# Folding the feed-forward weights' scale per output column into two f16 halves, with one VectorE operation for each output tile and a new order of work

## What was changed

The column scale is brought near a power of two, split into a high and a low f16 half, and multiplied into the ternary weights, which become `tern_hi` and `tern_lo`. The common power `w_up` is taken out again through the variance of the second statistics. The ternary product of each tile then takes four matmuls in place of two, and its output one `scalar_tensor_tensor` on VectorE in place of two operations. GpSimd adds x for no unit. The orders of all engines and of the loads are new; shown are those of the loads, of GpSimd, of VectorE and of the last part on ScalarE and TensorE. In the first part TensorE's and ScalarE's steps are interleaved anew as well, with the same steps in them.

```diff
@@ -44,7 +44,9 @@
 QUANT_MIN = 1e-5
 FLOOR = QUANT_MIN * 16.0 * LN_EPS ** 0.5
 UNITS = ((0, 0, 2), (0, 2, 2), (1, 0, 2), (1, 2, 1), (1, 3, 1))
-POOL_ADDS = (0, 1)
+POOL_ADDS = ()
+SCALED = (0, 1, 2, 3, 4)
+EXPONENT = 0x7F800000
...
+        level = [sb(f"level_{n}", [P, C], dt) for n, dt in (("full", F32), ("hi", F16), ("lo", F16))]
+        tern_hi = sb("tern_hi", [P, KC, C], F16)
+        tern_lo = sb("tern_lo", [P, KC, C], F16)
+        w_max, w_exp, w_up, w_up2 = (sb(n, [P, 1], F32) for n in ("w_max", "w_exp", "w_up", "w_up2"))
...
             load_wv()
             both_landed()
+            load_wf()
             load_x(1, 0)
-            load_wf()
             load_x(1, 1)
-            load_ctx()
             load_cT()
             load_late()
+            load_ctx()
             store(0)
             store(1)
...
                 by = 1.0 if k == 1 else float(C)
                 pool.wait_ge(stats_ready[k], u + 1)
-                if n == 2:
+                if k == 2 and u in SCALED:
+                    if n == 1:
+                        link(nc.gpsimd.tensor_scalar(var[k][u][:], mv[k][u][:, 1:2], by, by * LN_EPS, ALU.mult, ALU.add))
+                        link(nc.gpsimd.tensor_scalar(var[k][u][:], var[k][u][:], w_up2[:, 0:1], None, ALU.mult))
+                    else:
+                        link(nc.gpsimd.tensor_scalar(var[k][u][:], st[k][u][:, :, 2], by * LN_EPS, w_up2[:, 0:1],
+                                                     ALU.add, ALU.mult))
+                elif n == 2:
                     link(nc.gpsimd.tensor_scalar(var[k][u][:], st[k][u][:, :, 2], by / C, by * LN_EPS, ALU.mult, ALU.add))
                 else:
                     link(nc.gpsimd.tensor_scalar(var[k][u][:], mv[k][u][:, 1:2], by, by * LN_EPS, ALU.mult, ALU.add))
                 nc.gpsimd.tensor_tensor(rstd[k][u][:], var[k][u][:], mhalf[:, 0:n], ALU.pow).then_inc(rstd_ready[k], 1)
...
+            def weight_rest():
+                pool.wait_ge(level_ready, 2)
+                link(nc.gpsimd.tensor_tensor(w_up2[:], w_up[:], w_up[:], ALU.mult))
+                link(nc.gpsimd.tensor_tensor(level[2][:], level[0][:], level[1][:], ALU.subtract))
+
+            def ternary_level(j):
+                pool.wait_ge(tern_ready, 1)
+                pool.wait_ge(level_ready, 2)
+                out, scale = ((tern_hi, level[1]), (tern_lo, level[2]))[j]
+                nc.gpsimd.tensor_tensor(out[:], tern[:], scale[:].unsqueeze(1).broadcast_to([P, KC, C]), ALU.mult)\
+                    .then_inc(levels_ready, 1)
 
             constants()
...
             constants()
             input_rstd(0, slice(0, NH), 1)
             identity()
             input_rstd(0, slice(NH, NT), 2)
+            weights_abs_sum()
+            input_rstd(1, slice(0, 2), 3)
             masks()
-            input_rstd(1, slice(0, 2), 3)
-            weights_abs_sum()
             input_rstd(1, slice(2, 4), 4)
+            ternary_weights()
             input_with_bias(0, 0)
+            weight_rest()
+            ternary_level(0)
+            input_with_bias(0, 1)
+            unit_rstd(1, 0)
             value_lo(0)
-            unit_rstd(1, 0)
-            input_with_bias(0, 1)
             value_lo(1)
             input_with_bias(1, 0)
-            ternary_weights()
+            input_with_bias(1, 1)
             unit_rstd(1, 1)
-            input_with_bias(1, 1)
+            ternary_level(1)
             unit_rstd(1, 2)
             halves(0)
             unit_rstd(1, 3)
             unit_rstd(1, 4)
             halves(1)
+            halves(2)
             unit_rstd(2, 0)
-            halves(2)
+            halves(3)
+            halves(4)
             unit_rstd(2, 1)
+            output_step(0)
+            output_step(1)
             unit_rstd(2, 2)
-            halves(3)
-            output_step(0)
-            halves(4)
-            output_step(1)
             unit_rstd(2, 3)
             output_step(2)
             unit_rstd(2, 4)
-            output_added(0)
-            output_added(1)
             output_step(3)
             output_step(4)
...
+            def weight_levels():
+                act.wait_ge(w_up_ready, 1)
+                for out in level[:2]:
+                    nc.scalar.activation(out[:], wsb[:], ACT.Copy, scale=w_up[:, 0:1]).then_inc(level_ready, 1)
...
             rounding(1)
             quantised_taken(0)
+            sums_taken(3)
             quantised_taken(1)
-            sums_taken(3)
+            sums_taken(4)
             rounding(2)
-            sums_taken(4)
+            rounding(3)
             quantised_taken(2)
-            rounding(3)
             rounding(4)
             quantised_taken(3)
             quantised_taken(4)
...
+            def weight_scale():
+                dve.wait_ge(wsb_ready, 1)
+                link(nc.vector.tensor_reduce(w_max[:], wsb[:], AX.X, ALU.max))
+                link(nc.vector.tensor_scalar(w_exp[:].bitcast(I32), w_max[:].bitcast(I32), EXPONENT, None, ALU.bitwise_and))
+                nc.vector.tensor_scalar(w_up[:].bitcast(I32), w_exp[:].bitcast(I32), -1.0, 267.0 * 2.0 ** 23,
+                                        ALU.mult, ALU.add).then_inc(w_up_ready, 1)
...
             def output_last(u):
-                b, first, n = UNITS[u]
+                b = UNITS[u][0]
                 dve.wait_ge(y_psum, u + 1)
                 dve.wait_ge(qs_ready, u + 1)
-                parts = [place_a(u)[:, j * C:(j + 1) * C] for j in range(n)]
-                link(*[nc.vector.scalar_tensor_tensor(parts[j], parts[j], qs[u][:, j:j + 1], wsb[:], ALU.mult, ALU.mult)
-                       for j in range(n)])
                 for j, i in enumerate(tiles_of(u)):
-                    nc.vector.tensor_tensor(yout[b][:, i, :], parts[j], x3[b][:, i, :], ALU.add)\
-                        .then_inc(y_ready[u], 1)
+                    nc.vector.scalar_tensor_tensor(yout[b][:, i, :], place_a(u)[:, j * C:(j + 1) * C], qs[u][:, j:j + 1],
+                                                   x3[b][:, i, :], ALU.mult, ALU.add).then_inc(y_ready[u], 1)
 
             warm_rows()
             input_var(0, 0, slice(0, NH))
             normalise_input(0, (0, 1), 1)
             input_var(0, 1, slice(NH, NT))
-            input_lo(0, 0)
             m_scales()
             normalise_input(0, (2, 3), 2)
             m_low(0)
             m_low(1)
-            query_scales()
+            input_lo(0, 0)
             wv_scales()
             input_lo(0, 1)
+            query_scales()
             value_weights_lo()
             input_var(1, 0, slice(0, 2))
             query_lo(0, 0)
+            input_shift(1, slice(0, 2), 3)
             query_lo(0, 1)
-            input_shift(1, slice(0, 2), 3)
+            value_lo(0, 0)
             input_var(1, 1, slice(2, 4))
-            value_lo(0, 0)
-            input_shift(1, slice(2, 4), 4)
             maximum(0, 0)
             value_lo(0, 1)
+            input_shift(1, slice(2, 4), 4)
             maximum(0, 1)
+            ternary_scale()
+            weight_scale()
             maximum(0, 2)
-            ternary_scale()
             input_lo(1, 0)
+            maximum(0, 3)
+            ternary_step(0)
+            value_scale()
+            ternary_step(1)
             input_lo(1, 1)
-            value_scale()
-            maximum(0, 3)
-            output_scale(0, 0)
             prob_lo(0, 0)
             prob_lo(0, 1)
-            ternary_step(0)
+            output_scale(0, 0)
             query_lo(1, 0)
             query_lo(1, 1)
+            output_scale(0, 1)
             attended(0, 0)
+            maximum(1, 0)
             attended(0, 1)
-            maximum(1, 0)
             attended_stats(0)
             maximum(1, 1)
-            output_scale(0, 1)
-            ternary_step(1)
             prob_lo(0, 2)
+            prob_lo(0, 3)
             shift(0)
             maximum(1, 2)
             maximum(1, 3)
-            prob_lo(0, 3)
+            attended(0, 2)
             prob_lo(1, 0)
+            prob_lo(1, 1)
             output_scale(1, 0)
-            prob_lo(1, 1)
-            attended(0, 2)
             output_scale(1, 1)
             attended(0, 3)
             attended_stats(1)
...
             shift(2)
             attended(1, 2)
             attended_stats(3)
+            crossed_stats(0)
+            gated(1)
             attended(1, 3)
-            gated(1)
             shift(3)
             attended_stats(4)
             cross_attended(1)
+            gated(2)
             shift(4)
-            gated(2)
-            crossed_stats(0)
+            quant_scale(0)
+            cross_attended(2)
             crossed_stats(1)
-            cross_attended(2)
-            quant_scale(0)
             gated(3)
             crossed_stats(2)
             gated(4)
...
             cross_attended(3)
             cross_attended(4)
             crossed_stats(3)
+            quant_scale(2)
             crossed_stats(4)
-            quant_scale(2)
```

(98 more changed lines are left out.)

## What the kernel has to compute

```python
x = x + causal_attention(layernorm(x), Wq, bq, Wk, bk, Wv, bv)
x = x + cross_attention(layernorm(x), ctx, ctx, ctx)        # 64 context rows, gelu gate
xh = layernorm(x) @ H                                       # Hadamard, 256 x 256
scale = clip(max(abs(xh), axis=-1), 1e-5) / 7               # one per token
xq = clip(round(xh / scale), -8, 7) * scale
w_scale = clip(mean(abs(weight), axis=1), 1e-5)             # one per output channel
n = weight / w_scale
wq = where(n > 0.5, 1, where(n < -0.5, -1, 0)) * w_scale
x = x + einsum("bsi,oi->bso", xq, wq)
```

## Baseline

| | before |
|---|---|
| median time | 63.51 us (63.24 to 63.79) |
| profiled execution | 63.69 us |
| its span, slowest core (all cores) | 62.0 us (61.3 to 62.0) |
| TensorE matmul busy | 54.9 us, 89%, 429 instructions |
| VectorE busy | 48.1 us, 78%, 137 instructions |
| ScalarE busy | 42.8 us, 69%, 98 instructions |
| GpSimd busy | 31.0 us, 50%, 61 instructions |

### Profiler output for the unedited kernel

How to read it: one execution, slowest core, us unless ns; L and a number is a source line. 1 busy time by engine, 2 the same in 40 slices (tenths; PEclk the granted TensorE clock), 3 DMA queues, 4 the chain that set the end, 5 groups by cost and what they waited for, 6 DMA issues and landing times.

```text
span 62.0 us, 1309 instructions; the slowest of 8 cores (61.3 to 62.0 us)
## 1 busy us (share of the span) xinstructions
PE 54.9 (89%) x429; PEld 41.2 (66%) x429; DVE 48.1 (78%) x137; ACT 42.8 (69%) x98; POOL 31.0 (50%) x61
## 2 busy tenths in 40 slices
PE   1999978999999999999999999999999999976400
PEld 0336834888886589899759977677669979662100
DVE  1054059889989973877999999997899999998940
ACT  2610482959679965799599989685966869978200
POOL 4005007001665000005799929886599889899200
PEclk9999999999999999999999999999999999999975
DMA  0775825899200000000000000000000000002672
GB/s 0 224 126 111 289 97 118 172 339 244 100 0 11 0 0 0 0 5 11 5 0 0 0 0 0 0 0 0 11 0 0 0 0 5 0 0 79 255 258 85
DMA packets 2614, 3.94 MB, mean 64 GB/s; under 512 B 432, under 2 KB 1072, under 8 KB 2608
## 3 DMA queue, kind: packets, MB, share of 16 engines
q1 hardware_dynamic: 2464, 3.87, 21.5%
q10 hardware_dynamic: 144, 0.00, 0.1%
HBM read 2.82 MB, written 1.05 MB: 62 GB/s over the span
## 4 chain that ended last, share of the span: by engine, by line
PE 59%; DVE 14%; DMA 10%; issue 6%; ACT 4%; SPq 2%
PE bank L1000 41%; DMA x<-in_x 10%; PE bank L1194 3%; DVE bank L895 3%; PE bank L1165 3%; DVE pT_lo L828 3%; PE bank L1069 3%; DVE x L844 2%; PE bank L1202 2%; PE bank L1180 2%; PE bank L1144 2%; ACT rounded L581 2%; ACT qT L587 2%; PE bank L1190 1%; DVE yout L898 1%
## 5 line engine op out<-in xcount | busy, mean ns | idle before, releaser
L681 DVE BATCH_NORM_STATS2 st<-x 128x6 f32<-128x512 f32 x10 | 6.9, 696 | 4.7 <-DMA x<-in_x 4.6
L367 POOL TENSOR_TENSOR rstd<-var,mhalf 128x2 f32<-128x2 f32 x4 | 2.8, 704 | 12.8 <-DVE var L693 12.8
L391 POOL TENSOR_TENSOR rstd<-var,mhalf 128x2 f32<-128x2 f32 (+1 forms) x10 | 6.4, 645 | 0.8
L374 POOL TENSOR_TENSOR v_lo<-yout,v_hi 128x512 f16<-128x512 f32 x2 | 2.3, 1157 | 9.0 <-ACT v_hi L525 9.0
L1011 PE MATMUL bank<-warm 128*128 128x512 bf16 x14 | 5.4, 542 | 1.2 <-DVE warm L685 1.2
L419 POOL TENSOR_TENSOR sums<-x 128x256 f32<-128x256 f32 (+1 forms) x10 | 6.0, 620 | 0.4 <-DVE x L857 0.3
L1000 PE MATMUL bank<-v_hi,pT_hi 128*128 128x256 f16 x20 | 5.5, 274 | 0.1
L1000 PE MATMUL bank<-v_hi,pT_lo 128*128 128x256 f16 x20 | 5.5, 273 | 0.0
L1000 PE MATMUL bank<-v_lo,pT_hi 128*128 128x256 f16 x20 | 5.5, 272 | 0.0
L411 POOL TENSOR_TENSOR xv<-x,late_sb 128x512 f32<-128x512 f32 x4 | 5.2, 1302 | 0.0
L544 ACT ACTIVATE prob<-bank,ebias,exp_scale 128x128 f32<-128x128 f32 (+3 forms) x8 | 4.9, 621 | 0.1
(11 more groups left out here) (133 smaller groups left out, 163.1 us busy)
## 6 DMA issues: line engine op xcount, KB each, us to landing
x<-in_x SPq DMA_DIRECT2D x4, 256.0 KB, 4.2
out_y<-yout SPq DMA_DIRECT2D x3, 256.0 KB, 2.6
wk_sb<-in_wk SPq DMA_DIRECT2D x1, 256.0 KB, 4.1
wq_sb<-in_wq SPq DMA_DIRECT2D x2, 128.0 KB, 5.7
wvT_sb<-in_wvT SPq DMA_DIRECT2D x1, 256.0 KB, 5.8
wfT_sb<-in_wffnT SPq DMA_DIRECT2D x1, 256.0 KB, 4.2
ctx_sb<-in_ctx_kv SPq DMA_DIRECT2D x2, 128.0 KB, 4.6
late_sb<-in_late SPq DMA_DIRECT2D x1, 256.0 KB, 4.8
```

Of the source, the lines that this page charges most:

```text
L391: nc.gpsimd.tensor_tensor(rstd[k][u][:], var[k][u][:], mhalf[:, 0:n], ALU.pow).then_inc(rstd_ready[k], 1)
L681: return nc.vector.bn_stats(dst.rearrange("p i s -> p (i s)"), src[:, first:first + 2, :].rearrange("p i c -> p c i"))
```

## Expected

The prediction took TensorE's matmuls to bound the middle and ScalarE's roundings and code copies to set the pace towards the end. Its terms, -0.6 - 0.1 + 0.2 - 0.2 = -0.7 us, gave 62.8 us, between 61.9 and 64.0.

## On the chip

Run time went up by 1.5%.

| | before | after |
|---|---|---|
| median time | 63.56 us (63.24 to 64.25) | 64.49 us (64.15 to 65.6) |
| ratio, 95% interval | | 1.015 (1.0106 to 1.0194) |
| profiled execution | 63.69 us | 64.06 us |
| its spans, all cores | 61.3 to 62.0 us | 60.1 to 62.2 us |
| TensorE matmuls | 429 | 445 |

What follows compares the result with a forecast made beforehand.

Steps and rivals of the forecast that it cites:

- At the end, one operation in place of two, after four matmuls in place of two: After ScalarE's last copy, unit 4 needs four matmuls and one VectorE operation, ending at about 59.0 us: 0.6 us less.
- The first stores start earlier: Without GpSimd's two sums, which are not on the chain, the first output stores start earlier: 0.1 us gained.
- Twelve of the 16 matmuls fit in TensorE's gaps: Before the last unit, most of twelve added ternary matmuls fit in TensorE's gaps; 0.2 us lost.
- The new order and the shorter middle: In the middle, the second ternary step, 0.69 us, leaves VectorE's full stretch; new order 0.2 us gained, with little certainty.
- The way to be slower: Twelve matmuls, 1.8 us, land whole on ScalarE's chain, ahead of transposes; less 0.6 at the end, 64.7 us; no own chance.

## Afterwards

### Why the prediction was wrong

The prediction was 62.8 us (61.9 to 64.0), 0.7 us faster; measured were 64.49 us, 0.93 us slower by the medians, a ratio of 1.015 (1.0106 to 1.0194).

**The main cause** is that the 16 added matmuls lengthen the time outside the span. Time less the longest core's span was 1.71 us before and 2.25 us after. With the products of the low half of the ternary weights left out, and nothing else, TensorE has 429 matmuls again, that figure is back at 1.72 us, and the ratio to before falls from 1.015 to 1.0027, while the span does not change (62.1 us with and without). In the changed kernel an instruction block of 16 KB is fetched on four of the eight cores 1.7 to 1.8 us after their last instruction; it takes 0.9 to 1.2 us. The DMA records of core 7 from 60 to 67 us have it:

```profile
q1 hardware_dynamic: 121, 0.10, 5.3%
q8 instruction: 1, 0.02, 0.8%
```

None of the eight cores has it before the change or with the high half alone. Sixteen one-column matmuls put into the warming up of the kernel before bring it back on two of eight cores, with 0.17 us more outside the span (1.82 to 2.13 us, where the kernel before had 1.68 to 1.77) and a ratio of 1.0056. That the length of TensorE's stream does it is shown by these two runs. That the end of the program waits for the block is inferred. For it speaks the profiled execution of the changed kernel: core 7, with the block, has the longest time at a span of 61.7 us, and core 1, without it, has the longer span of 62.2 us. Against the block as the whole of it speaks the run with the 16 one-column matmuls, where the core with the longest time has no block and still has 1.9 us outside its span. So the size, 0.54 us in one program and 0.17 in the other, is not fully explained. The Trainium skill ("Runtime: NRT & Kernel Launch", Instruction fetch mechanics) has instructions fetched ahead in blocks of 16 KiB, which agrees with the size seen, and calls the cost of a block boundary mostly hidden; in this case the time outside the span rose by 0.54 us in the program with a block past its last instruction.

**The second cause** is a hold of VectorE by GpSimd, worth 0.6 us by the stage that it lengthens. It took back most of what the tail had gained. The stage from the first gelu to the first rounding took 10.74 us before, 11.40 after, and 10.81 when the operation that scales by the inverse row sums was split from 128x2 into two of 128x1 elements. That change alone took the ratio from 1.015 to 1.0022, and the medians from 64.37 to 63.76 us. This is from five of its ten executions; over all executions of each kernel the split gained 0.2 us (64.46 to 64.28) and leaving out the 16 matmuls 0.6 us (64.46 to 63.86). The operation took up to 1.37 us, as long as a sum of GpSimd's beside it; the pieces took 0.26 to 0.28 us. The hold comes with the new order: with that order and the old weights and output the operation still took up to 1.37 us, and the stage 11.31. The Trainium skill ("SBUF — State Buffer", Who interferes with whom) says that a `tensor_scalar` of VectorE can enter a two-port mode, and then shares a port pair with GpSimd as an exclusive lock; the 1.37 us beside GpSimd's 1.27 agree with that.

Step by step:

- *At the end, one operation in place of two, after four matmuls in place of two: 0.6 us less.* Right. VectorE's last output came 10.41 us after the first rounding in place of 11.19, 0.78 us less. This is with the new order around it; the new output in the old order was not measured.
- *The first stores start earlier: 0.1 us.* It brought nothing: from the last output to the end of the span were 2.4 us before and 2.5 after.
- *Twelve of the 16 matmuls fit in TensorE's gaps, 0.2 us lost.* Right inside the span, and too cautious: the tail takes 10.42 us with eight ternary products of two matmuls and 10.41 with four each. The step that failed is that a matmul in a gap is free. The 16 matmuls cost 0.54 us outside the span, which was no term of the sum at all.
- *The new order and the shorter middle bring 0.2 us.* Wrong in sign. VectorE's busy time from 30 to 35 us did fall, from 4.88 to 4.23 us. But GpSimd's sums now stand beside VectorE's short operation: 0.66 us lost from the first gelu to the first rounding, of which 0.57 are lost without any scaled weights. Nothing speaks for VectorE's three added operations as the reason: with the power of two as a constant, which removes them, the ratio is 1.012 (1.0015 to 1.0226, from two executions), and the holds grow in their place.
- *The new order of the loads* had no term of its own in the sum. With the feed-forward weights loaded ahead of the second sequence, four of the eight cores wait for that sequence, up to 0.8 us, and GpSimd's masks and TensorE's scores behind it. The span then varies from 60.1 to 62.2 us by core, in place of 61.3 to 62.0, so that the early gain reaches only the quick cores. With the two loads exchanged the spans were 61.3 to 61.7 us in the one profiled execution; what that is worth in time was not settled.
- *The way to be slower, 64.7 us: twelve matmuls on the chain through ScalarE.* The time came near it by another way: without half of the ternary matmuls the tail is just as long.
- The new order cannot be judged without the new output, to which it is fitted. With the new order and the old weights and output the kernel took 66.25 us, 1.037 of before: its tail is 12.95 us, as VectorE waits 1.27 us in it for GpSimd. The scaled output is worth 2.5 us there.

By the medians that the ratios rest on (64.37 and 63.58 us) the loss is 0.79 us: 0.54 outside the span and about 0.2 inside, where -0.78 in the tail, +0.66 in the stage ahead and the slow cores' early waits almost cancel.

### What to carry to other kernels

Compare the time with the longest span before adding up savings inside it: a step that adds instructions to the engine with the longest program can cost after the last of them, even where each fits into a gap. Look for short VectorE operations whose duration varies from use to use; if it follows GpSimd's operations beside them, change the operation's shape before moving work. And for a kernel on eight cores read a new order of loads on the core that starts slowest, since that one can set the time.

### What the runs showed of the hardware

- With 16 more matmuls on TensorE a further instruction block of 16 KB is fetched near the end of the program on some cores. That goes with 0.17 to 0.54 us more outside the span, and with more scatter there: 1.68 to 1.77 us before, 1.73 to 3.0 us after.
- That block can also fall among the last stores. In the profiled execution of the kernel with the split operation it came at 59.3 us on core 6, and the wait for the last store took 3.5 us there, as SyncE's row shows (total, times, longest):

```profile
SPq L69 <- DMA out_y<-yout: 3.5, 1, 3.5
```

  On core 3 of the same execution, without a block at that place, the row reads:

```profile
SPq L69 <- DMA out_y<-yout: 1.7, 1, 1.7
```

  Core 6 had a span of 63.1 us and the other seven 60.7 to 61.3 us. With the power of two as a constant the same is seen on core 2: a block at 59.3 us, and a span of 63.8 us where the others have 61.9 to 62.6. No run isolates this.

- VectorE's `tensor_scalar` on 128x2 f32 elements in SBUF took from 0.29 to 1.37 us as GpSimd's large operations ran beside it or not; on 128x1 elements 0.26 to 0.28 us. The reciprocal on 128x2 elements just ahead of it took 0.15 to 0.17 us throughout.
